# Agent attention and a filtered activation: weighted sums over uncentred x, the mean taken off afterwards

## The chip, the cores and the metric

The kernel runs on the eight cores of one Trainium2 chip. Each core has two of the sixteen images of the batch and all the weights; the cores exchange nothing. The time is that of the slowest core, in microseconds of device time. Five engines work in a core, each through its own queue in order: TensorE (PE; its weight loads are PEld), VectorE (DVE), ScalarE (ACT), GpSimd (POOL) and SyncE (SP, which here only starts DMAs). They wait for each other by semaphores.

## The reference, cut to what matters

The input x is (16, 512, 32, 32). Layer 0 normalises x by groups of 16 channels and adds agent attention to x; layer 1 normalises the sum again, upsamples it with a 12-tap filter, applies a leaky ReLU with a clamp, filters and subsamples, and adds. The change lies in the attention of layer 0:

```
x_flat = x.reshape(B, C, N).transpose(0, 2, 1)
k, v = kv[0], kv[1]          # kv = x_flat @ kv_w.T, by heads
agent_attn = softmax(einsum('bhad,bhnd->bhan', a, k) * scale)   # over the N = 1024 tokens
agg = einsum('bhan,bhnd->bhad', agent_attn, v)
```

There are 8 heads of 64 channels and 49 agents a head, so 392 rows of `agent_attn`; `a` are agents made from a pooled x by two small convolutions. Here `x_flat` is the normalised x, that is (x - mean) times rstd of its group.

## The kernel before, in words

The agents are multiplied into the key and query weights ahead of time (`fold_agents`), so that scores come straight from the normalised x. Every product of large matrices is done in three passes over high and low parts: a copy on ScalarE into a rounded type gives the high part, a subtraction on VectorE or GpSimd the low part (`mm3`: high x low, low x high, high x high). x lies in SBUF twice: `xn`, normalised, channels on the partitions, made by ScalarE ahead of the image; and `xT`, loaded already transposed from a second copy of the input, 8 tiles of 128 tokens by 512 channels, not normalised.

For one image the stage works through the 8 token tiles n in two rounds.

*Scores* (`k_scores`, `q_scores`, `turn_q`). For each tile TensorE makes the key scores (12 matmuls of 392 columns), then the query scores of the tile before, then four transposes of a finished query softmax. Around it ScalarE copies the next tile's high part of `xn` (`x_split`), copies the key scores out (`sT_copy`) and takes the query exponentials (`q_exp`); VectorE makes the low part (`x_rest`, L1266), the running maximum over tiles (`k_max`, L1408), and the query softmax's maximum and sum (`q_sub`, L1432 and L1433; `q_sum`, L1442); GpSimd multiplies by the reciprocal (`q_norm`, L825 to L835). Behind the last tile the running maximum is transposed (`turn_max`, L1828), reduced on VectorE (`k_max_end`), and spread to all partitions by TensorE (`spread_max`).

*Weighted sums* (`aggregate_x`). For each tile VectorE subtracts the maximum (`k_sub`, L1424), ScalarE takes the exponential (`k_exp`) and its high part (`p_split`), VectorE the low part (`p_rest`, L1484), and TensorE adds x times weights in four PSUM banks, 12 matmuls of 392 columns a tile (channel tiles of 128, three passes). GpSimd adds the weights over the tiles (`ksum_run`, L856). Behind the last tile ScalarE copies the four banks times rstd into `pxT` (`px_copy`), TensorE multiplies them by the value weights (`w_vT`, 16 small products, 32 instructions), sums `ksum_run` over partitions with a column of ones, and goes on to the agents' output matrices.

For the sums x must be centred: in the first score tile TensorE spreads the group means to all partitions (`spread_means`), ScalarE copies them out, and GpSimd subtracts them from each tile of `xT` in place (`x_center`, L813). In the second round ScalarE and VectorE or GpSimd then split each centred tile into a ring of three buffers (`xT_split` and `xT_rest`, L449), tiles 3, 5 and 7 on GpSimd (`POOL_XT`), the others on VectorE; the ring's buffers come free as TensorE finishes tiles (`px_step`). `px_copy` runs on ScalarE behind the four products; the value product waits for all four copies and goes through one quarter of the output after the other.

The order on each engine is the order of the Python code in that engine's block. SyncE starts the loads of `xT`: for image 0 in two halves, for image 1 in single tiles during layer 1 of image 0.

Every ScalarE copy made by the helper `copy` has L910 in the profile, every matmul but the transposes L1693.

Of the kernel before, what the change touches and what calls it, by code (L numbers as in the profile page):

```python
# [13 lines left out]
P = 128  # L14
# [149 lines left out]
POOL_XT = (3, 5, 7)  # L164
# [21 lines left out]
def build(nc, x, x_turned, wq, wk, wvT, pwT, projT, proj, w1T, w2T, dw_w, dw_b, bn_g, bn_b, bn_m, bn_v, pw_b,  # L186
          proj_b, enh1_b, enh2_b, bias, up_f, down_f, out, agent_dram, filt_dram, bias_dram, strip_up_dram, strip_dn_dram):
    with ExitStack() as ctx:
# [66 lines left out]
        pxT = part(NT * (C + AGS), CT, AGS)  # L255

# [7 lines left out]
        means = part(NT * (C + AGS) + 2 * C, C)  # L264
# [112 lines left out]
        xT_loaded, means_made, means_ready = [sem("xT_loaded0"), sem("xT_loaded1")], sem("means_made"), sem("means_ready")  # L377
        xT_ready = sem("xT_ready")
# [56 lines left out]
        def xT_ring(n, k):  # L435

            if n % 3 < 2:
                return reg_f[:, 2 * (n % 3) + k, :]
            return reg_y_r[:, 6 * AGS + HALF * k:6 * AGS + HALF * k + HALF]
# [7 lines left out]
        def xT_low_part(eng, n):  # L447

            return eng.tensor_tensor(xT_ring(n, 1), xT[:, n, :], xT_ring(n, 0).bitcast(F32), ALU.subtract)  # L449
# [220 lines left out]
        def _(pool):  # L670
# [137 lines left out]
            def image(b, ahead):  # L808
                def x_center(n):

                    pool.wait_ge(means_ready, b + 1)
                    pool.wait_ge(xT_loaded[n // (NT // 2)], 16 * (1 + b * NT // 2))
                    pool.tensor_tensor(xT[:, n, :], xT[:, n, :], means, ALU.subtract).then_inc(xT_ready, 1)  # L813
# [27 lines left out]
                for n in range(CT):  # L841
                    x_center(n)
                for n in range(NT - 1):
                    q_norm(n)
                    if 2 <= n < 2 + NT - CT:
                        x_center(CT - 2 + n)

                for k in range(1, NT):
                    if k in (1, 3, 5):
                        pool.wait_ge(xT_high, NT * b + k + 3)  # L850
                        xT_low_part(pool, k + 2).then_inc(xT_low[1], 1)
# [56 lines left out]
        def _(act):  # L908
# [85 lines left out]
            def image(b, ahead):  # L994
# [15 lines left out]
                def xT_split(n):  # L1010

                    act.wait_ge(xT_ready, NT * b + n + 1)
                    if n < 3:
                        act.wait_ge(sq_made, NT * b + (7 if n == 0 else 8))
                    else:
                        act.wait_ge(px_step, 7 * b + n - 2)
                    copy(xT_ring(n, 0), xT[:, n, :]).then_inc(xT_high, 1)

                def p_split(n):

                    act.wait_ge(kexp_ready, NT * b + n + 1)
                    if n == 1:

                        act.wait_ge(xT_ready, NT * (b + 1))
                    copy(pT_ring(n, 0), pT[:, n, :]).then_inc(p_high, 1)
# [12 lines left out]
                for n in range(NT):  # L1038
# [3 lines left out]
                    if n == 0:  # L1042

                        act.wait_ge(means_made, b + 1)
                        copy(means, psum[:, 4, :]).then_inc(means_ready, 1)
                    if n == NT - 1:
                        xT_split(0)
                    if n:
                        q_exp(n - 1)
                    if 3 <= n < NT - 1:  # L1050
                        qT_copy(n - 3)
                k_exp(0)
                p_split(0)
                qT_copy(4)
                xT_split(1)
                k_exp(1)
                p_split(1)
                for n in range(2, NT):
                    xT_split(n)
# [91 lines left out]
        def _(dve):  # L1151
# [252 lines left out]
            def image(b, ahead):  # L1404
# [49 lines left out]

                for n in range(NT):
# [4 lines left out]
                    if n == NT - 1:  # L1460
                        k_max_end()
# [14 lines left out]
                def xT_rest(n):  # L1476

                    dve.wait_ge(xT_high, NT * b + n + 1)
                    xT_low_part(dve, n).then_inc(xT_low[0], 1)

# [7 lines left out]
                xT_rest(0)  # L1488
# [5 lines left out]
                xT_rest(1)  # L1494
                p_rest(1)
                for n in range(2, NT):
                    if n + 1 < NT:
                        k_sub(n + 1)
                    if n in VECTOR_XT:
                        xT_rest(n)  # L1500
                    p_rest(n)
                    if n == 2:
                        q_sub(7)
# [4 lines left out]
                    if n == 5:  # L1508
                        qT_rest(6)
                qT_rest(7)  # L1510
# [12 lines left out]
                dve.reciprocal(krec[:], psum[0:PAIR, 1, 0:CT]).then_inc(krec_ready, 1)  # L1523
# [167 lines left out]
        def _(pe):  # L1691
# [121 lines left out]
            def image(b, ahead):  # L1813
# [46 lines left out]
                def aggregate_x(n):  # L1860
# [6 lines left out]
                    if n == 0:  # L1867

                        pe.wait_ge(means_ready, b + 1)
                        pe.wait_ge(g_low, 8 * (b + 1))  # L1870
                        pe.wait_ge(qsub_ready, NT * b + NT - 1)
                    for t in range(CT):
                        ts = slice(P * t, P * t + P)
                        ins = mm3(psum[:, PX_BANKS[t], 0:AGS], xT_ring(n, 0)[:, ts], xT_ring(n, 1)[:, ts],
# [36 lines left out]
                for n in range(NT):  # L1911
                    k_scores(n)
                    if n == 0:
                        spread_means()
# [236 lines left out]
```

## Time and profile before

| what | us |
|---|---|
| median of 3 runs (525.96 to 527.44) | 527.03 |
| profiled execution | 531.73 |
| its span, slowest core (core 0) | 530.0 |
| spans of the eight cores | 518.8 to 530.0 |
| TensorE busy in the span | 479.8 |
| VectorE, ScalarE, GpSimd busy | 332.0, 224.1, 209.6 |

Busy time is the time in which an engine had an instruction in work; the rest of the span it waited or issued. TensorE's matmuls overlap, so the difference of two starts says more than the duration of one. The granted clock is a share of TensorE's full speed. An idle time in brackets names the instruction whose end released the waiting one.

### The profile page before, as it was taken

Reading aid. Unit: us, or ns where it says so; the run is one execution under the profiler, and the core shown is the slowest. Engines: PE = TensorE matmul, PEld = TensorE weight load, DVE = VectorE, ACT = ScalarE, POOL = GpSimd, SP = SyncE. Lnnn points to the kernel's source line nnn. Section 1 sums busy time; section 2 is a strip of 40 time slices with the busy share of each in tenths; the row PEclk is TensorE's granted clock in tenths of the full one; section 3 lists DMA queues with packets and bytes.
Section 4 is the critical chain, followed back from the end, with each engine's and each line's share of the span. In section 5 each row is a group of like instructions: output and inputs, shape, how many; then the busy total and the mean of one; then the engine's idle time right before and its main releaser. Section 6 shows DMA issues by size and latency. Waiting matters only on the chain.

```text
span 530.0 us, 7806 instructions; the slowest of 8 cores (518.8 to 530.0 us)
## 1 busy us (share of the span) xinstructions
PE 479.8 (91%) x2667; PEld 413.2 (78%) x2667; DVE 332.0 (63%) x728; ACT 224.1 (42%) x398; POOL 209.6 (40%) x332
## 2 busy tenths in 40 slices
PE   0199999988999998989999999897999999999996
PEld 0165799877588886878889999887678887889996
DVE  4682457895542366888676557897532255856774
ACT  0240433474341033447775534284421024647763
POOL 7420054665053017946583043557043005523320
PEclk9998998999999998789999999999999999979998
DMA  7731595000110229546794200000110017457642
GB/s 181 235 132 51 156 347 123 1 1 18 37 28 6 75 60 267 171 125 177 199 265 122 77 17 1 1 1 1 50 33 5 0 41 218 131 136 208 180 134 79
DMA packets 41145, 54.20 MB, mean 102 GB/s; under 512 B 9537, under 2 KB 27741, under 8 KB 41107
## 3 DMA queue, kind: packets, MB, share of 16 engines
q1 hardware_dynamic: 29891, 34.14, 21.8%
q0 software_dynamic: 6016, 11.09, 8.8%
q10 hardware_dynamic: 5200, 8.48, 5.1%
q8 instruction: 21, 0.34, 0.3%
q14 instruction: 17, 0.14, 0.1%
HBM read 40.29 MB, written 11.72 MB: 98 GB/s over the span
## 4 chain that ended last, share of the span: by engine, by line
PE 72%; DVE 15%; POOL 4%; DMA 3%; ACT 3%; issue 2%; SPq 0%; DVEq 0%; POOLq 0%; ACTq 0%
PE psum L1693 69%; DVE reg_f_r L1572 2%; DVE reg_f_r L449 2%; PE psum L1896 2%; POOL reg_y L785 1%; DVE reg_a_r L1484 1%; DMA xin<-in_x 1%; DVE reg_a L1424 1%; DMA reg_a<-grid_scratch 1%; DVE reg_m_r L1484 1%; ACT reg_f_r L910 1%; ACT reg_a L910 1%; DVE x_r L1450 1%; DVE reg_y L1408 1%; DVE reg_y L1433 1%
## 5 line engine op out<-in xcount | busy, mean ns | idle before, releaser
L490 POOL DMA_DIRECT2D reg_a<-grid_scratch x94 | 56.4, 600 | 125.5 <-DMA grid_scratch<-reg_a 63.6
L1572 DVE TENSOR_TENSOR reg_f_r<-reg_a,reg_f_r 117x512 fp32r<-117x512 f32 x90 | 64.3, 715 | 42.9 <-ACT reg_f_r L910 42.7
L1122 ACT ACTIVATE reg_y<-psum 128x512 f32<-128x512 f32 x90 | 53.7, 596 | 63.2 <-PE psum L1693 63.2
L1693 PEld LDWEIGHTS psum<-op_dn,reg_y 128*128 128x128 f32 x512 | 70.9, 201 | 6.8 <-DVE reg_y L1607 1.1
L910 ACT ACTIVATE reg_f_r<-reg_a 117x512 fp32r<-117x512 f32 (+1 forms) x102 | 63.8, 625 | 18.2 <-DMA reg_a<-grid_scratch 8.1
L1693 PE MATMUL psum<-op_dn,reg_y 128*128 128x117 f32 (+5 forms) x512 | 70.4, 282 | 0.0
L1693 PE MATMUL psum<-reg_f_r,op_up 119*128 119x512 f32 x192 | 64.3, 446 | 6.0 <-DVE reg_f_r L1572 5.9
L1693 PE MATMUL psum<-reg_a_r,reg_f_r 128*128 128x392 f32 x264 | 65.0, 346 | 4.2 <-DVE reg_a_r L1484 2.8
L1693 PEld LDWEIGHTS psum<-reg_a_r,reg_f_r 128*128 128x128 f32 x264 | 48.4, 191 | 5.7 <-issue 4.4
L813 POOL TENSOR_TENSOR reg_a<-reg_a 128x512 f32<-128x512 f32 x16 | 24.4, 1536 | 59.4 <-ACT reg_a L910 59.4
L1693 PE MATMUL psum<-w_2T_hl_r,reg_y_r 128*128 128x512 f32 x128 | 44.3, 399 | 0.0
L1607 DVE TENSOR_SCALAR reg_y<-reg_y 128x512 f32<-128x512 f32 x90 | 42.1, 468 | 2.7 <-ACT reg_y L1122 2.6
L1693 PEld LDWEIGHTS psum<-reg_f_r,op_up 119*128 119x128 f32 x192 | 33.6, 201 | 12.6 <-DVE reg_f_r L1572 8.0
L1587 DVE TENSOR_TENSOR x<-psum,xin 128x512 f32<-128x512 f32 x16 | 11.1, 695 | 45.1 <-PE psum L1693 45.1
L871 POOL TENSOR_TENSOR xn_r<-reg_a,reg_y_r 128x512 fp32r<-128x512 f32 x16 | 22.4, 1408 | 35.9 <-DVE reg_a L1545 35.7
L1693 PE MATMUL psum<-reg_y_r,reg_f_r 128*128 128x392 f32 (+1 forms) x96 | 35.8, 373 | 0.0
L1693 PE MATMUL psum<-reg_m_r,reg_f_r 128*128 128x392 f32 x120 | 31.1, 351 | 3.4 <-DVE reg_m_r L1484 3.4
L1693 PE MATMUL psum<-reg_y_r,reg_a_r 128*128 128x512 f32 (+2 forms) x80 | 30.4, 384 | 0.0
L1693 PEld LDWEIGHTS psum<-reg_a,reg_y 128*128 128x128 f32 x208 | 28.0, 200 | 2.2 <-DVE reg_y L1607 0.5
L1693 PEld LDWEIGHTS psum<-w_2T_hl_r,reg_y_r 128*128 128x128 f32 x128 | 24.1, 188 | 5.5
L1693 PE MATMUL psum<-reg_a_r,reg_y_r 128*128 128x512 f32 (+1 forms) x88 | 27.8, 382 | 0.1
L1093 ACT ACTIVATE reg_a<-x,small 128x512 f32<-128x512 f32 x4 | 5.3, 1371 | 53.5 <-DVE small L1234 53.5
(207 smaller groups left out, 959.1 us busy)
## 6 DMA issues: line engine op xcount, KB each, us to landing
reg_a<-grid_scratch POOLq DMA_DIRECT2D x68, 117.0 KB, 3.9
reg_a<-grid_scratch SPq DMA_DIRECT2D x60, 117.0 KB
xin<-in_x SPq DMA_DIRECT2D x8, 512.0 KB, 7.2
grid_scratch<-reg_a SPq DMA_DIRECT2D x32, 128.0 KB, 3.0
out<-x SPq DMA_DIRECT2D x16, 256.0 KB
reg_a<-grid_scratch POOLq DMA_DIRECT2D x26, 110.0 KB, 2.9
reg_a<-grid_scratch SPq DMA_DIRECT2D x26, 110.0 KB
reg_a<-in_x_turned SPq DMA_DIRECT2D x2, 1024.0 KB, 13.2
```

The costliest lines, as they stand in the source:

```text
L449: return eng.tensor_tensor(xT_ring(n, 1), xT[:, n, :], xT_ring(n, 0).bitcast(F32), ALU.subtract)
L490: eng.dma_start(raw[0:rows * cols_, g % RAW, CELL * j:CELL * j + CELL], bass.AP(tensor=grid_dram.tensor, offset=cell(pair, k0, l0), ap=ste ...
L813: pool.tensor_tensor(xT[:, n, :], xT[:, n, :], means, ALU.subtract).then_inc(xT_ready, 1)
L871: pool.tensor_tensor(h1_lo[:, f, cs], h1_tmp[:, i % 2, :], h1_hi[:, f, cs].bitcast(F32), ALU.subtract)\
L910: return act.activation(out_, in_, ACT.Copy, scale=scale)
L1122: act.activation(ypt[:, s % RING, :], psum[:, 6 + s % 2, :], ACT.Prelu, alpha=SLOPE).then_inc(leaky_ready, 1)
L1484: dve.tensor_tensor(pT_ring(n, 1), pT[:, n, :], pT_ring(n, 0).bitcast(F32), ALU.subtract)\
L1572: dve.tensor_tensor(win_lo[0:WIN_N, s % 2, :], raw[0:WIN_N, (STEPS * b + s) % RAW, :], win_hi[0:WIN_N, s % 2, :].bitcast(F32), ALU.subtrac ...
L1587: dve.tensor_tensor(x2[:, t, cs], psum[:, (4 + i) % 8, :], xin[:, t, cs], ALU.add).then_inc(x2_ready, 1)
L1607: dve.tensor_scalar(y, y, CLAMP / ROOT2, -CLAMP / ROOT2, ALU.min, ALU.max).then_inc(y_ready, 1)
L1693: return pe.matmul(out_, lhsT, rhs, start=start, stop=stop, **kw)
L1896: ins = pe.transpose(psum[:, 4 + q % 2, CELL * k + P * c:CELL * k + P * c + P], x2n[:, c, at:at + P], ident[:])
```

## The change

- The means are no longer spread, copied and subtracted. The weighted sums run over x as it was loaded.
- x is split while the scores run. ScalarE copies tile n - 1 of `xT` behind the score copy of tile n; its high part goes into the columns of `xn` that the scores no longer need (a tile pair's 256 columns, once both its low parts are made), its low part replaces `xT` in place. No ring of three is left. GpSimd subtracts for tiles 0 to 4, one ahead of each `q_norm`; VectorE for tile 5 between `k_max` and `k_max_end`, and for tiles 6 and 7 behind `p_rest(2)` and `p_rest(3)`.
- `p_split` waits for its own ring of four (`px_step`), which the split of x had covered before.
- Behind the last sum TensorE spreads the column sums of `ksum_run` to all partitions (one fp32 product, 392 columns, into bank 1), and VectorE adds shift times them to each copied tile (shift is -mean times rstd).
- The value product goes by channel tiles: the products of tile k follow as soon as tile k is done. The sums for the reciprocal go to bank 3.

```diff
-POOL_XT = (3, 5, 7)
+POOL_XT = (0, 1, 2, 3, 4)
...
+        xT_all_lo = part(0, NT, C, of=reg_a_r)
...
-        def xT_ring(n, k):
...
+        def xT_hi(n):
+            return xn_r[:, :, P * n:P * n + P]
+        def xT_lo(n):
+            return xT_all_lo[:, n, :].rearrange("p (t s) -> p t s", t=CT)
...
-                def x_center(n):
-                    pool.wait_ge(means_ready, b + 1)
-                    pool.wait_ge(xT_loaded[n // (NT // 2)], 16 * (1 + b * NT // 2))
-                    pool.tensor_tensor(xT[:, n, :], xT[:, n, :], means, ALU.subtract).then_inc(xT_ready, 1)
+                def xT_rest(n):
+                    pool.wait_ge(xT_high, NT * b + n + 1)
+                    xT_low_part(pool, n).then_inc(xT_low[1], 1)
...
-                for n in range(CT):
-                    x_center(n)
                 for n in range(NT - 1):
+                    if n < len(POOL_XT):
+                        xT_rest(n)
                     q_norm(n)
-                    if 2 <= n < 2 + NT - CT:
-                        x_center(CT - 2 + n)
...
                 for k in range(1, NT):
-                    if k in (1, 3, 5):
-                        pool.wait_ge(xT_high, NT * b + k + 3)
-                        xT_low_part(pool, k + 2).then_inc(xT_low[1], 1)
...
                 def xT_split(n):
-                    act.wait_ge(xT_ready, NT * b + n + 1)
-                    if n < 3:
-                        act.wait_ge(sq_made, NT * b + (7 if n == 0 else 8))
-                    else:
-                        act.wait_ge(px_step, 7 * b + n - 2)
-                    copy(xT_ring(n, 0), xT[:, n, :]).then_inc(xT_high, 1)
+                    act.wait_ge(xT_loaded[n // (NT // 2)], 16 * (1 + b * NT // 2))
+                    act.wait_ge(x_low, NT * b + n // 2 * 2 + 2)
+                    copy(xT_hi(n), xT[:, n, :].rearrange("p (t s) -> p t s", t=CT)).then_inc(xT_high, 1)
...
                 def p_split(n):
...
-                    if n == 1:
-                        act.wait_ge(xT_ready, NT * (b + 1))
+                    if n == 0:
+                        act.wait_ge(sq_made, NT * b + NT - 1)
+                    if n >= 4:
+                        act.wait_ge(px_step, 7 * b + n - 3)
...
                     sT_copy(n)
-                    if n == 0:
-                        act.wait_ge(means_made, b + 1)
-                        copy(means, psum[:, 4, :]).then_inc(means_ready, 1)
-                    if n == NT - 1:
-                        xT_split(0)
+                    if n:
+                        xT_split(n - 1)
                     if n:
                         q_exp(n - 1)
...
+                xT_split(NT - 1)
                 k_exp(0)
                 p_split(0)
                 qT_copy(4)
-                xT_split(1)
...
                 for n in range(2, NT):
-                    xT_split(n)
                     k_exp(n)
...
                     if n == NT - 1:
+                        xT_rest(VECTOR_XT[0])
                         k_max_end()
...
                 k_sub(0)
-                xT_rest(0)
...
                 k_sub(2)
-                xT_rest(1)
...
-                    if n in VECTOR_XT:
-                        xT_rest(n)
                     p_rest(n)
+                    if n in (2, 3):
+                        xT_rest(VECTOR_XT[n - 1])
...
+                dve.wait_ge(ksum_spread, b + 1)
+                for t in range(4):
+                    dve.wait_ge(px_ready, 4 * b + t + 1)
+                    dve.scalar_tensor_tensor(pxT[:, t, :], psum[:, 1, 0:AGS], shift[0][:, t:t + 1], pxT[:, t, :],
+                                             ALU.mult, ALU.add).then_inc(px_centred, 1)
                 qT_rest(7)
...
-                def spread_means():
-                    pe.wait_ge(norm_ready, b + 1)
-                    pe.wait_ge(g_low, 8 * b + 5)
-                    for t in range(CT):
-                        ins = mm(psum[:, 4, P * t:P * t + P], gs[:, t, 0:1].broadcast_to([P, P]), ident[:], True, True)
-                    ins.then_inc(means_made, 1)
...
+                pe.wait_ge(ksum_run_ready, b + 1)
+                mm(psum[:, 1, 0:AGS], ones[:, 0:1].broadcast_to([P, P]), ksum_run, True, True).then_inc(ksum_spread, 1)
                 turn_q(7)
...
-                pe.wait_ge(px_ready, 4 * b + 4)
-                for t in range(4):
-                    for k in range(CT):
-                        ins = mm(psum[:, 0, PAIR * t:PAIR * t + PAIR], w_vT[:, k, P * t:P * t + P],
-                                 pxT[:, k, PAIR * t:PAIR * t + PAIR], k == 0, k == CT - 1)
-                ins.then_inc(agg_made, 1)
-                pe.wait_ge(ksum_run_ready, b + 1)
-                for t in range(4):
-                    ins = mm(psum[0:PAIR, 1, t:t + 1], ksum_run[:, PAIR * t:PAIR * t + PAIR], ones[:], True, True)
+                for k in range(CT):
+                    pe.wait_ge(px_centred, 4 * b + k + 1)
+                    for t in range(4):
+                        ins = mm(psum[:, 0, PAIR * t:PAIR * t + PAIR], w_vT[:, k, P * t:P * t + P],
+                                 pxT[:, k, PAIR * t:PAIR * t + PAIR], (k, t) == (0, 0), k == CT - 1, skip_group_check=True)
+                ins.then_inc(agg_made, 1)
+                pe.wait_ge(qsub_ready, NT * b + NT)
+                for t in range(4):
+                    ins = mm(psum[0:PAIR, 3, t:t + 1], ksum_run[:, PAIR * t:PAIR * t + PAIR], ones[:], True, True)
                 ins.then_inc(ksum_made, 1)
```

## Rows read from the trace of the kernel before

**Rows 1.** The page's part 4: shares of the chain of waits by engine.

```profile
PE 72%; DVE 15%; POOL 4%; DMA 3%; ACT 3%; issue 2%; SPq 0%; DVEq 0%; POOLq 0%; ACTq 0%
```

**Rows 2.** Busy time by stretch, image 1: us, busy (count) by engine, clock, DMA.

```profile
307.00:341.00 34.00, 33.98 (x199) 33.25 (x197) 24.66 (x42) 12.48 (x26) 15.60 (x19) 1.00 0.00 0
...
349.00:371.20 22.20, 19.02 (x104) 17.76 (x104) 17.95 (x29) 13.29 (x26) 15.57 (x16) 1.00 0.00 1
```

**Rows 3.** TensorE's timeline, image 1, from the last score tile: start, us, [idle before].

```profile
342.63 0.64 PE L1828 MATMUL psum<-ident,reg_y 128*98 128x128 f32 x4 [1.66 <-DVE reg_y L1408]
...
348.99 2.37 PE L1693 MATMUL psum<-reg_a_r,reg_f_r 128*128 128x392 f32 x12 [0.71 <-issue]
...
359.86 2.37 PE L1693 MATMUL psum<-reg_a_r,reg_f_r 128*128 128x392 f32 x12 [0.99 <-DVE reg_a_r L1484]
...
366.38 4.55 PE L1693 MATMUL psum<-reg_m_r,reg_f_r 128*128 128x392 f32 x24 [1.72 <-DVE reg_m_r L1484]
...
370.77 0.60 PE L1905 MATMUL psum<-ident,reg_y 128*128 128x128 f32 x4
...
371.61 3.81 PE L1693 MATMUL psum<-reg_a,w_vT 128*128 128x98 f32 x32 [0.24 <-ACT reg_a L910]
...
376.38 3.67 PE L1693 MATMUL psum<-w_p,agg 128*98 128x512 f32 x8 [0.35 <-DVE agg L1520]
```

**Rows 4.** The same timeline on core 7, image 1.

```profile
369.94 4.54 PE L1693 MATMUL psum<-reg_m_r,reg_f_r 128*128 128x392 f32 x24 [1.74 <-DVE reg_m_r L1484]
```

**Rows 5.** TensorE's timeline, image 1, second score tile.

```profile
309.01 1.05 PE L1693 MATMUL psum<-ident,gs 128*128 128x128 f32 x8
```

**Rows 6.** VectorE's timeline, image 1, score stage.

```profile
326.84 0.56 DVE L1408 TENSOR_TENSOR reg_y<-reg_y,reg_a 128x392 f32<-128x392 f32 x1
...
327.94 0.57 DVE L1432 TENSOR_REDUCE qmax<-psum 128x8 f32<-128x392 f32 x1 [0.53 <-DVE reg_y L1408]
...
331.72 1.64 DVE L1408 TENSOR_TENSOR reg_y<-reg_y,reg_a 128x392 f32<-128x392 f32 x1
```

**Rows 7.** GpSimd's timeline, image 1, score stage.

```profile
324.98 0.68 POOL L825 TENSOR_TENSOR reg_y<-reg_y,qsum 128x294 f32<-128x294 f32 x1 [2.14 <-DVE qsum L1444]
...
331.21 1.73 POOL L813 TENSOR_TENSOR reg_a<-reg_a 128x512 f32<-128x512 f32 x1
```

**Rows 8.** VectorE's timeline, image 1, behind the maximum.

```profile
345.70 0.56 DVE L1424 TENSOR_TENSOR reg_a<-reg_a,psum 128x392 f32<-128x392 f32 x1
...
346.18 1.76 DVE L449 TENSOR_TENSOR reg_f_r<-reg_a,reg_f_r 128x512 fp32r<-128x512 f32 x1
```

**Rows 9.** ScalarE's timeline, image 1, weighted sums and copies.

```profile
345.78 0.53 ACT L1008 ACTIVATE reg_y<-reg_y 128x392 f32<-128x392 f32 x1 [0.70 <-DVE reg_y L1433]
...
369.35 2.21 ACT L910 ACTIVATE reg_a<-psum,small 128x392 f32<-128x392 f32 x4 [4.72 <-PE psum L1693]
```

**Rows 10.** Groups by line and shape: count, busy us, mean ns, idle before.

```profile
L856 POOL TENSOR_TENSOR reg_y<-reg_y,reg_a 128x392 f32<-128x392 f32 x12 | 14.3, 1189 | 0.5
...
L449 DVE TENSOR_TENSOR reg_f_r<-reg_a,reg_f_r 128x512 fp32r<-128x512 f32 x8 | 9.5, 1184 | 0.0
...
L1424 DVE TENSOR_TENSOR reg_a<-reg_a,psum 128x392 f32<-128x392 f32 x16 | 8.8, 551 | 0.2
...
L1484 DVE TENSOR_TENSOR reg_m_r<-reg_a,reg_m_r 128x392 fp32r<-128x392 f32 x8 | 8.0, 1018 | 0.0
...
L1529 DVE SCALAR_TENSOR_TENSOR reg_a_r<-psum,krec,reg_f_r 98x512 fp32r<-98x512 f32 x8 | 6.0, 751 | 4.1 <-ACT reg_f_r L910 3.7
```

**Rows 11.** The transposed input on core 0: its second issue, then all landings.

```profile
59.80 0.72 SPq L576 DMA_DIRECT2D reg_a<-in_x_turned  x1
...
DMA to landing us min/median/max: 4.4/5.0/18.0
```

**Rows 12.** Busy time by stretch: score stage of image 0, then of image 1.

```profile
80.00:85.00 5.00, 5.00 (x28) 4.95 (x27) 3.39 (x8) 2.09 (x4) 2.04 (x4) 0.81 0.78 177
...
330.00:335.00 5.00, 5.00 (x31) 4.96 (x30) 4.70 (x7) 1.50 (x4) 2.94 (x4) 1.00 0.00 0
```

More of the change, by code:

```diff
@@ L262, in build @@
         x_ring = [reg_f[:, 0:2], reg_f[:, 2:4], part(NT * (C + AGS), 2, C, of=reg_a_r)]
-        means = part(NT * (C + AGS) + 2 * C, C)
         STRIP = 11272
@@ L376, in build @@
         ksub_ready, kexp_ready, ksum_run_ready, ksum_made = sem("ksub_ready"), sem("kexp_ready"), sem("ksum_run_ready"), sem("ksum_made")
-        xT_loaded, means_made, means_ready = [sem("xT_loaded0"), sem("xT_loaded1")], sem("means_made"), sem("means_ready")
-        xT_ready = sem("xT_ready")
+        xT_loaded, ksum_spread, px_centred = [sem("xT_loaded0"), sem("xT_loaded1")], sem("ksum_spread"), sem("px_centred")
         krec_ready = sem("krec_ready")
@@ L433, in ring @@
             return x_ring[n % 3][:, k, :].rearrange("p (t s) -> p t s", t=CT)
-        def xT_ring(n, k):
-            if n % 3 < 2:
-                return reg_f[:, 2 * (n % 3) + k, :]
-            return reg_y_r[:, 6 * AGS + HALF * k:6 * AGS + HALF * k + HALF]
+        def xT_hi(n):
+            return xn_r[:, :, P * n:P * n + P]
+        def xT_lo(n):
+            return xT_all_lo[:, n, :].rearrange("p (t s) -> p t s", t=CT)
         def pT_ring(n, k):
@@ L447, in xT_low_part @@
         def xT_low_part(eng, n):
-            return eng.tensor_tensor(xT_ring(n, 1), xT[:, n, :], xT_ring(n, 0).bitcast(F32), ALU.subtract)
+            return eng.tensor_tensor(xT_lo(n), xT[:, n, :].rearrange("p (t s) -> p t s", t=CT), xT_hi(n).bitcast(F32), ALU.subtract)
         def x2n_part(t, half):
@@ L1453, in qT_rest, with xT_rest @@
                     dve.tensor_tensor(low, src[32:64, FULL], low.bitcast(F32), ALU.subtract).then_inc(qT_low, 1)
+                def xT_rest(n):
+                    dve.wait_ge(xT_high, NT * b + n + 1)
+                    xT_low_part(dve, n).then_inc(xT_low[0], 1)
                 for n in range(NT):
@@ L1474, in image @@
                         qT_rest(n - 3)
-                def xT_rest(n):
-                    dve.wait_ge(xT_high, NT * b + n + 1)
-                    xT_low_part(dve, n).then_inc(xT_low[0], 1)
                 def p_rest(n):
@@ L1522, in image @@
                 dve.wait_ge(ksum_made, b + 1)
-                dve.reciprocal(krec[:], psum[0:PAIR, 1, 0:CT]).then_inc(krec_ready, 1)
+                dve.reciprocal(krec[:], psum[0:PAIR, 3, 0:CT]).then_inc(krec_ready, 1)
                 dve.wait_ge(krec_ready, b + 1)
@@ L1867, in aggregate_x @@
                     if n == 0:
-                        pe.wait_ge(means_ready, b + 1)
                         pe.wait_ge(g_low, 8 * (b + 1))
@@ L1872, in aggregate_x @@
                     for t in range(CT):
-                        ts = slice(P * t, P * t + P)
-                        ins = mm3(psum[:, PX_BANKS[t], 0:AGS], xT_ring(n, 0)[:, ts], xT_ring(n, 1)[:, ts],
+                        ins = mm3(psum[:, PX_BANKS[t], 0:AGS], xT_hi(n)[:, t, :], xT_lo(n)[:, t, :],
                                   pT_ring(n, 0), pT_ring(n, 1), n == 0, n == NT - 1)
@@ L1912, in image @@
                     k_scores(n)
-                    if n == 0:
-                        spread_means()
                     if n == NT - 1:
```

## The prediction, made before the changed kernel was run

> **What bounds the kernel now.** I read four views: the page's chain of waits, the busy times by stretch, TensorE's timeline through one image's attention, and the same timeline on another core. The chain is 72% TensorE and 15% VectorE [rows 1], so a change pays where TensorE waits for VectorE. The stretches of image 1 show where that is: in the score stage (307 to 341 us) TensorE is busy 33.98 of 34.00 us, in the weighted sums (349 to 371.2) only 19.02 of 22.20, while VectorE is busy 17.95 there [rows 2]. TensorE's timeline names the gaps [rows 3]: 1.66 us ahead of the four transposes of the maximum at 342.63, waiting for VectorE's running maximum; 0.71 ahead of the first weighted-sum tile at 348.99; then 0.99 and 1.72 in front of later tiles, each released by L1484 (p_rest, the low half of the weights). Call T the end of the weighted sums, where the transposes of row 370.77 start. From 348.99 to T are 21.78 us. The matmuls need 8 tiles of 2.2 (the last two take 366.38 to 370.77) and one set of transposes of 0.60: 18.2. So 3.6 us an image are waits. Core 7 has the 1.74 us gap in the same place [rows 4], as do the others, so the slowest core gains what core 0 gains. Image 0 has the same gaps some 241 us earlier.
>
> **The change, part by part** (times of image 1; image 0 where it differs).
>
> *Means off TensorE.* Eight matmul instructions behind the first score tile go; they start at 309.01 and take 1.05 with their overlap [rows 5], and the next tile starts at 309.82. In a stage with TensorE always busy this is 0.81 us, and all later scores move up by that. ScalarE's copy of the means goes too.
>
> *GpSimd's centring against its new splits.* Eight centrings of x (L813) go, five subtractions (xT_rest 0 to 4) come, one ahead of each q_norm in GpSimd's queue. Each needs ScalarE's copy, there long before, so it starts when the q_norm ahead of it ends. Their cost falls on VectorE: in the row where the running maximum k_max meets a centring that began at 331.21 and took 1.73, it takes 1.64; without one, 0.56 [rows 6, 7]. The old centrings met k_max(5) and k_max(6); the new splits follow q_norm(1) to q_norm(3) and meet k_max(4), k_max(5) and k_max(6): one meeting more, 1.08 us. How much gets through: VectorE's q_max at 327.94 had waited 0.53 [rows 6] for TensorE's third q tile; with TensorE 0.81 earlier and k_max(4) 1.08 longer it starts at 326.84 - 0.81 + 1.64 = 327.67, 0.27 earlier than before. Behind it VectorE runs without slack through tiles 5 to 7 (each k_max stretched, each iteration longer than TensorE's), so the running maximum ends, and the transposes at 342.63 start, 0.27 earlier, not 0.81. In image 0 this stage ran at a lower clock, so VectorE waits more for TensorE and loses less of the shift: I take 0.68, an estimate towards the full 0.81. Bounds: 0.81 earlier (no meeting) and 0.8 later (a second new meeting, at k_max(3)).
>
> *ScalarE's eight copies into the score stage.* ScalarE is busy 12.48 of 34.00 us there [rows 2], waiting for VectorE before every q_exp; seven copies of 0.6 go into those waits: nothing. If that cover were gone, 0.6 each. The eighth, xT_split(7), stands between q_exp(6) and k_exp(0) and is on the path (next part). VectorE's one split here, xT_rest(5), stands between k_max(7) and the reduction of the maximum, where VectorE has to wait for the four transposes (0.64 in rows 3) anyway: nothing, or 0.7 if GpSimd meets it.
>
> *From the maximum's transposes to the first weighted sum.* Before: 348.99 - 342.63 = 6.36. On that path VectorE's first k_sub, at 345.70, is followed by xT_rest(0), which takes 1.76 because the last centring holds it [rows 8]. Both go. After: q_exp(6) starts 3.15 behind the transposes, as at 345.78 [rows 9]; then in ScalarE's order q_exp 0.53, xT_split(7) 0.6, k_exp(0) 0.53, p_split(0) 0.53, then p_rest(0) 0.55 on VectorE, unheld: 5.9. So 0.45 less. Bounds: 1.0 less (xT_split(7) costs nothing; TensorE's own work ends about there), 0.2 more (p_rest(0) held).
>
> *The weighted sums.* VectorE's chain from k_sub(0) at 345.70 to the last p_rest, about 367.2, has no gap: 21.5 us. Of it, eight p_rest average 1.03 us though one alone takes 0.55, and five xT_rest, 0.68 alone, up to 1.76 [rows 8, 10]: some 5.7 us an image are waits for GpSimd. After the change three xT_rest are gone (1.9), and of GpSimd's work the three splits and the overhanging centring, 5.5 of some 16.5 us, so a third of the waits (1.9). The chain becomes 17.7 us; begun at 345.4, the last p_rest ends near 363.1. TensorE, begun at 342.36 + 5.9 = 348.3, needs 18.2: its last tile starts at 364.3, behind VectorE. So TensorE becomes the bound of this stage and waits only where VectorE is still short: p_rest(3), held up by xT_rest(6) and q_sub(7), ends near 355.7 when TensorE wants it at 355.3. I leave 0.5 for that: T = 348.3 + 18.2 + 0.5 = 367.0, the stage 18.7 instead of 21.78, 3.1 less. Bounds: 3.6 less (no wait), 0.4 less (rival 1 nearly whole).
>
> *The tail.* Behind T, before: ScalarE's four copies run from T - 1.42 to T + 0.79 [rows 9]; the value product starts at 371.61, T + 0.84, and runs 3.65 us. After: TensorE first spreads the column sums. That is one fp32 product of 392 columns; four of 512 columns take 3.67 [rows 3], so 0.92 x 392/512 = 0.70. Then VectorE adds shift times them to each copied tile. The trace has no such operation with 392 columns; its nearest are a scalar_tensor_tensor out of PSUM with 512 columns, 0.751, and a k_sub of 392 columns, 0.551 [rows 10]; scaled, the first gives 0.58. So the first centred tile is there at T + 0.70 + 0.1 + 0.58, the turn_q(7) transposes lie beside that, and the product, now by tiles, starts at T + 1.45. A tile's four products take 3.65/4 = 0.91, longer than the next centring, so TensorE does not wait again: it ends at T + 5.1 instead of T + 4.49. **0.6 us more.** Bounds 0.2 and 1.3. Moving the tail's qT_rest(7) behind the centrings costs nothing: it ends about T + 3.9, ahead of the value product. The reciprocal of the sums moves to another bank: nothing.
>
> *The input.* ScalarE now needs the transposed x in the first score tiles, not behind them. In image 0 its second half is issued at 59.80, and no landing on this tensor takes over 18.0 us [rows 11]: by 77.8, while the fifth copy is due near 90. Nothing, with 12 us in hand; if it came late, ScalarE's queue and with it x_split would stand still.
>
> **The sum.** Image 1: -0.27 - 0.45 - 3.1 + 0.6 = -3.2. Image 0: -0.68 - 0.45 - 3.1 + 0.6 = -3.6. Together **-6.8 us**. Nothing between the images or behind them is bound to a clock of its own there, so both shifts reach the end. The profiled execution took 531.73 us (span 530.0), 0.9% above the median of the runs, 527.03; I take the same microseconds off the median: **520.2 us**.
>
> **The rivals.**
> 1. *VectorE stays the bound of the weighted sums.* Each running sum of GpSimd (L856, 1.19 us [rows 10]) starts on the k_exp that p_split also waits for, so it can begin just ahead of each p_rest. Were every p_rest held for a whole sum, 8 x 1.19 = 9.5, the chain would be 17.7 - 3.8 + 9.5 = 23.4, T = 345.4 + 23.4 + 2.2 = 371.0, and with the tail's 0.6 each image ends 0.8 later, less what image 0's scores gain: about 528. For it: waits of this kind are in the trace. Against it: p_rest stands behind a k_sub and often a q step, so it comes late in the sum, and the mean wait so far is 0.48. The Trainium skill, "SBUF — State Buffer", section "SBUF: two separate sides", says that of a VectorE operation with two SBUF inputs and a GpSimd one that reads SBUF, whichever starts first holds a shared port pair for its whole instruction and the other blocks fully. By that rule the 9.5 is the ceiling, and the 1.64 of row 331.72 is such a case.
> 2. *The column sums come late.* TensorE now waits for them ahead of turn_q(7). If GpSimd ended them as late as before (about 369.9, just ahead of the old T), the gain of that stage would be spent there: about 526.5. Against it: what delayed them were the splits and centrings that go; by my schedule they end near 364.
> 3. *The granted clock falls (the slower side).* Image 0's score stage shows 0.81 of full speed for some 15 us, neither the 2.4 nor the 1.2 GHz level: 28 matmuls in 5 us against 31 at 1.00 [rows 12]. If the fuller TensorE brought that level to all of image 1's scores and sums and to image 0's sums, some 92 us of matmuls would take 31/28, 9.8 us more: 527.0 - 6.8 + 9.8 = 530. It decides against the change once about two thirds of that time is affected. Against it: TensorE is already busy 33.98 of 34 us in rows 2 at clock 1.00. The Trainium skill, "TensorE: Matmul & The Clock Gate", section "Seeing it yourself", describes a current limit that can hold all cores of a die at 13/16 of the clock, 0.81. Rows 12 agree with that figure in image 0 and show none of it in image 1; by the rule alone the result would be the 530 of this rival.
>
> **How the numbers follow.** Forecast 0.77, rival 1 0.09, rival 2 0.05, rival 3 0.09. The forecast's bounds, in us an image: scores -0.8 to +0.8, start -1.0 to +0.2, sums -3.6 to -0.4, tail +0.2 to +1.3; not all ends at once, so -10 to -3 for both images, 517 to 524. For 8 in 10 I go to 516.0 and 525.0, towards rivals 1 and 2. 0.3% is 1.6 us, about what a measurement of this kernel tells from no change: faster 0.79, within 0.12, slower 0.09.
>
> **What would show it.** Right: no matmul instructions on gs; k_max(4) stretched like k_max(5); the transposes of the maximum 0.3 to 0.7 earlier in each image; from them to the first sum 5.9; T 18.7 behind that; the value product starting near T + 1.45, its 32 instructions still 3.65. Wrong: L1484's successor releasing TensorE more than twice an image by over half a microsecond; GpSimd releasing the spread product; ScalarE waiting for the input DMA; a clock under 1.00 in 349 to 371.

## The result, and the profile of the changed kernel

Run side by side, the changed kernel took 522.87 us (median of 9 runs, 520.52 to 524.36) and the kernel before 529.34 (median of 9, the three runs of above among them). The ratio is 0.989, with a 95% interval of 0.9865 to 0.9914: 5.8 us faster (4.6 to 7.1). The forecast was 6.8 us less and 520.2 us, the range 516 to 525. In the next section a median is of all runs of a kernel, and a ratio leaves out the few slower executions that any of these kernels can have.

The page of the changed kernel: the span, the busy time of each engine with its share and instructions, and the shares of the chain of waits, as in [rows 1].

```profile
span 521.1 us, 7764 instructions; the slowest of 8 cores (512.9 to 521.1 us)
...
PE 477.0 (92%) x2655; PEld 410.5 (79%) x2655; DVE 327.6 (63%) x732; ACT 221.9 (43%) x396; POOL 192.2 (37%) x320
...
PE 73%; DVE 12%; DMA 4%; POOL 4%; issue 3%; ACT 3%; SPq 0%; DVEq 0%; POOLq 0%; ACTq 0%
```

VectorE's share of the chain fell from 15% to 12%. The busy times by stretch of image 1, as in [rows 2], say where. The columns are us, then busy (count) of TensorE, weight loads, VectorE, ScalarE, GpSimd, then clock and DMA.

```profile
301.20:336.70 35.50, 33.73 (x192) 32.52 (x191) 25.89 (x46) 15.94 (x32) 15.17 (x20) 1.00 0.00 0
342.60:361.20 18.60, 18.21 (x101) 17.48 (x102) 14.96 (x27) 9.88 (x20) 11.13 (x13) 1.00 0.00 1
```

The second row is the weighted sums: a stretch of 18.6 us instead of 22.2, with TensorE busy for nearly all of it. The first is the score stage, still 35.5 us long. TensorE's timeline of the same image, as in [rows 3] (start, us, instruction, idle time before and its releaser; all rows below are of core 0 and image 1 unless a core is named):

```profile
336.73 0.65 PE L1820 MATMUL psum<-ident,reg_y 128*98 128x128 f32 x4 [1.78 <-DVE reg_y L1396]
...
342.62 0.42 PE L1685 MATMUL psum<-reg_a_r,xn_r 128*128 128x392 f32 x1 [0.25 <-issue]
...
350.02 0.42 PE L1685 MATMUL psum<-reg_m_r,xn_r 128*128 128x392 f32 x1 [0.31 <-DVE reg_m_r L1473]
...
361.17 0.82 PE L1685 MATMUL psum<-reg_y,ones 128*128 128x392 f32 x2
361.83 0.60 PE L1886 MATMUL psum<-ident,reg_y 128*128 128x128 f32 x4
362.71 3.81 PE L1685 MATMUL psum<-reg_a,w_vT 128*128 128x98 f32 x32 [0.28 <-DVE reg_a L1500]
...
367.48 3.67 PE L1685 MATMUL psum<-w_p,agg 128*98 128x512 f32 x8 [0.35 <-DVE agg L1512]
```

From these starts an image falls into four parts. The first score tile starts at 301.20 (before: 306.79). The sums end at 361.17, where the product with `ones` begins.

| part of an image (us) | before | after | change | forecast |
|---|---|---|---|---|
| first score tile to maximum's transposes, image 1 | 35.84 | 35.53 | -0.31 | -0.27 |
| the same in image 0, clock 1.00 (core 3) | 35.82 | 35.56 | -0.26 | -0.68 |
| transposes to first weighted sum | 6.36 | 5.89 | -0.47 | -0.45 |
| weighted sums | 21.78 | 18.55 | -3.23 | -3.1 |
| end of sums to the agents' product (w_p) | 5.61 | 6.31 | +0.70 | +0.6 |

That is 3.3 us an image and 6.6 in all, at clock 1.00; after the change the four parts of both images add up to the same on all eight cores within 0.1 us. The profiled core 0 shows more, 8.9 us between the spans: 1.1 of it is the clock of image 0's score stage, which before ran at 0.81 for a while [rows 12], and 1.15 us lie ahead of image 0's scores and between the images, where the cores differ among themselves by several us in either kernel.

In the score stage 1.78 us of waiting stand ahead of the transposes, more than the 1.66 of before. VectorE's subtraction ahead of a running maximum (L1254, the low part of the next tile) and four running maxima, then the GpSimd row that goes with the first:

```profile
319.76 0.69 DVE L1254 TENSOR_TENSOR reg_a_r<-xn,reg_a_r 128x512 fp32r<-128x512 f32 x1
320.37 1.65 DVE L1396 TENSOR_TENSOR reg_y<-reg_y,reg_a 128x392 f32<-128x392 f32 x1
...
325.82 1.64 DVE L1396 TENSOR_TENSOR reg_y<-reg_y,reg_a 128x392 f32<-128x392 f32 x1
...
331.27 1.64 DVE L1396 TENSOR_TENSOR reg_y<-reg_y,reg_a 128x392 f32<-128x392 f32 x1
...
336.08 0.59 DVE L1396 TENSOR_TENSOR reg_y<-reg_y,reg_a 128x392 f32<-128x392 f32 x1
```

```profile
319.81 1.77 POOL L450 TENSOR_TENSOR reg_a_r<-reg_a,xn_r 128x512 fp32r<-128x512 f32 x1
```

Three of the four maxima take 1.64 or 1.65 instead of 0.56 to 0.59, as the forecast said. GpSimd's split runs until 321.58 and the maximum that began at 320.37 ends 0.44 behind it: its 1.08 us more look like time in which it stood still. The split is held in its turn: it begins 0.05 behind VectorE's subtraction and takes 1.77, where the same split takes 1.28 when it meets nothing (e5 below).

### The profile page after: what moved, and what is told of

It reads as the page before. It is cut to its first block, busy times and chain, and to the rows that moved or that the text cites. A ratio compares the mean times of both kernels' runs of the same rounds, so it can differ in the third digit from the quotient of the medians.

```text
span 521.1 us, 7764 instructions; the slowest of 8 cores (512.9 to 521.1 us)
## 1 busy us (share of the span) xinstructions
PE 477.0 (92%) x2655; PEld 410.5 (79%) x2655; DVE 327.6 (63%) x732; ACT 221.9 (43%) x396; POOL 192.2 (37%) x320
## 4 chain that ended last, share of the span: by engine, by line
PE 73%; DVE 12%; DMA 4%; POOL 4%; issue 3%; ACT 3%; SPq 0%; DVEq 0%; POOLq 0%; ACTq 0%
PE psum L1685 70%; DVE reg_f_r L1564 2%; PE psum L1877 2%; POOL reg_y L786 1%; DVE reg_y L1396 1%; DMA xin<-in_x 1%; DMA reg_a<-grid_scratch 1%; ACT reg_f_r L905 1%; DVE reg_y L1421 1%; DVE qmax L1420 1%; DVE reg_a L1412 1%; DMA reg_y<-agent_scratch 1%; DVE reg_y L1599 1%; DMA agent_scratch<-reg_m 1%; POOL reg_m L757 1%
## 5 line engine op out<-in xcount | busy, mean ns | idle before, releaser
L905 ACT ACTIVATE reg_f_r<-reg_a 117x512 fp32r<-117x512 f32 x90 | 56.2, 624 | 9.4 <-DMA reg_a<-grid_scratch 7.2
L1685 PE MATMUL psum<-reg_a_r,reg_f_r 128*128 128x392 f32 x192 | 49.9, 341 | 0.0
L450 POOL TENSOR_TENSOR reg_a_r<-reg_a,xn_r 128x512 fp32r<-128x512 f32 x10 | 15.6, 1562 | 62.8 <-ACT xn_r L905 62.8
L1685 PEld LDWEIGHTS psum<-reg_a_r,reg_f_r 128*128 128x128 f32 x192 | 35.2, 188 | 0.0
L1685 PE MATMUL psum<-reg_a_r 128*128 128x392 f32 x96 | 27.5, 340 | 0.0
L1003 ACT ACTIVATE reg_y<-reg_y 128x392 f32<-128x392 f32 x16 | 8.5, 532 | 43.1 <-DVE reg_y L1421 43.1
```

The costliest lines, as they stand in the source:

```text
L450: return eng.tensor_tensor(xT_lo(n), xT[:, n, :].rearrange("p (t s) -> p t s", t=CT), xT_hi(n).bitcast(F32), ALU.subtract)
L905: return act.activation(out_, in_, ACT.Copy, scale=scale)
L1003: act.activation(qp[:, n % 2, :], qp[:, n % 2, :], ACT.Exp).then_inc(qexp_ready, 1)
L1685: return pe.matmul(out_, lhsT, rhs, start=start, stop=stop, **kw)
```

## The experiments

Each run was given two theories beforehand. For e1 they are: A, the prediction's, the gain is the split of x leaving the weighted sums, where VectorE was the bound; B, it is the means leaving, because their centrings held VectorE in the scores. The edits are cut to what matters. "The changed kernel" below is the one profiled above; the kernel before took 528.61 us in the runs of e1 to e4 and 527.83 in those of e5 to e8.

**e1, the means alone taken out of the kernel before.**

```diff
-                for n in range(CT):
-                    x_center(n)
                 for n in range(NT - 1):
                     q_norm(n)
-                    if 2 <= n < 2 + NT - CT:
-                        x_center(CT - 2 + n)
...
-                    if n == 0:
-                        spread_means()
...
```

> The kernel before without the means: no spreading, no copy of them, no centring on GpSimd (so the sums run over uncentred x and the mean is not taken off at all); the split of x stays where it was, in the weighted sums. Before, an image takes 35.83 us from its first score tile to the transposes of the maximum (turn_max), 6.36 to the first weighted sum, 21.78 for the sums, 5.61 to the agents' output product. Theory A (the gain of the change is the split leaving the sums, as the prediction's sum has it): scores 0.8 shorter, start 0.1, sums 0.5 shorter for the overhanging centring alone, 1.4 an image, the whole 2.8 us faster than before. Rival B (the centrings held VectorE's running maximum, and with them gone the whole wait of 1.66 us ahead of turn_max goes too): scores 33.5 to 33.7, sums still 21 or more, 3 us an image, 6 us faster: as fast as the change itself.

Measured: 522.45 us, ratio 0.9885 (0.9865 to 0.9906), as fast as the change itself. TensorE's timeline of image 1, whose score stage starts at 301.09:

```profile
334.61 0.64 PE L1811 MATMUL psum<-ident,reg_y 128*98 128x128 f32 x4 [0.22 <-DVE reg_y L1391]
...
340.07 2.37 PE L1676 MATMUL psum<-reg_a_r,reg_f_r 128*128 128x392 f32 x12
...
350.94 2.38 PE L1676 MATMUL psum<-reg_a_r,reg_f_r 128*128 128x392 f32 x12 [1.01 <-DVE reg_a_r L1467]
...
357.48 4.56 PE L1676 MATMUL psum<-reg_m_r,reg_f_r 128*128 128x392 f32 x24 [1.75 <-DVE reg_m_r L1467]
361.88 0.60 PE L1887 MATMUL psum<-ident,reg_y 128*128 128x128 f32 x4
```

Scores 33.52, as rival B said: 2.3 less, for 0.81 of matmuls and the whole wait of 1.66 less the 0.22 that is left. The start is 5.46, 0.9 less. The sums are 21.81, with the waits of before, so the 0.5 that theory A took off them is not there. For this run B's numbers hold and A's do not: without the means 3.2 us an image go in the scores and at the start. For the change itself A holds: a like sum comes from the weighted sums, and 2.0 of the 2.3 us in the scores are given back, because GpSimd's new splits meet the maxima as the centrings did. Against e1, moving the split is worth 3.2 in the sums and costs 2.0 in the scores and 0.4 at the start, and taking the mean off afterwards, which e1 leaves out, costs 0.7 in the tail: from first score tile to agents' product 66.28 us against e1's 66.40.

**e2, the splits of GpSimd earlier in its queue, behind a wait.**

```diff
                     pool.wait_ge(xT_high, NT * b + n + 1)
+                    if n:
+                        pool.wait_ge(qsub_ready, NT * b + n + 1)
...
+                xT_rest(0)
                 for n in range(NT - 1):
-                    if n < len(POOL_XT):
-                        xT_rest(n)
+                    if n + 1 < len(POOL_XT):
+                        xT_rest(n + 1)
                     q_norm(n)
```

> The changed kernel with GpSimd's splits 1 to 4 each one place earlier in its queue (ahead of q_norm(n-1)) and held until VectorE's q_sub(n), so that none runs beside a running maximum. Changed kernel: scores 35.54 us, turn_max waits 1.78 for VectorE, three k_max take 1.64. Theory A (a k_max that meets a GpSimd split is held, and VectorE thereby ends the score stage): every k_max 0.56 to 0.7, turn_max's wait under 0.4, scores 33.9 to 34.4, so 1.2 to 1.6 an image and 2.4 to 3.2 us in all less than the changed kernel; the rest of the image as before. Rival B (VectorE is late for its other reasons: it waits for TensorE's q tile and ScalarE's exponential in turn): scores 35.3 or more, under 0.5 us in all.

Measured: 521.35 us, ratio 0.9859 (0.9831 to 0.9887); scores 34.50, 1.0 less than the changed kernel, between the theories. No maximum takes over 1.04 and the wait ahead of the transposes of the maximum is down to 0.12, but GpSimd's timeline shows what took its place:

```profile
323.70 1.29 POOL L450 TENSOR_TENSOR reg_a_r<-reg_a,xn_r 128x512 fp32r<-128x512 f32 x1 [1.91 <-DVE reg_y L1424]
324.94 0.68 POOL L827 TENSOR_TENSOR reg_y<-reg_y,qsum 128x294 f32<-128x294 f32 x1
325.58 0.83 POOL L833 TENSOR_TENSOR reg_y<-reg_y,qsum 128x90 f32<-128x90 f32 x1
326.38 0.74 POOL L837 TENSOR_TENSOR reg_y<-reg_y,qsum 128x128 f32<-128x128 f32 x1
```

q_norm's three parts stand behind the split, 0.7 us late, and now they meet VectorE (0.83 and 0.74 instead of 0.34 and 0.42). TensorE's transposes of the query softmax wait for them; the longest such wait in this stage reads `[0.57 <-POOL reg_y L837]`.

**e5, the same order, released by the running maximum itself.**

```diff
...
+                    if n:
+                        pool.wait_ge(kmax_step, (NT - 2) * b + n + 1)
...
                     if n < NT - 1:
-                        link(ins)
+                        ins.then_inc(kmax_step, 1)
+                        dve.wait_ge(kmax_step, (NT - 2) * b + n)
```

> As the run that spaced GpSimd's splits, but each split is let go as soon as VectorE's running maximum of its tile has ended (a count of its own on k_max), not a q_sub later, so that q_norm behind it is ready before TensorE's transposes want it. There the scores took 34.50 us: no k_max over 1.04, but TensorE waited for GpSimd's q_norm ahead of the transposes; the kernel before without the means had 33.52. Theory A (both waits are the split's place in GpSimd's queue): scores 33.5 to 33.9, so 1.6 to 2.0 us an image and 3.2 to 4.0 in all less than the changed kernel. Rival B (q_sub and q_norm meet the split now, and the hold only moves to them): scores 34.3 or more, no better than the later release.

Measured: 518.07 us, ratio 0.9822 (0.9795 to 0.9849). GpSimd's split and the q_norm behind it, then VectorE's maximum of that tile, then TensorE's transposes of the maximum:

```profile
321.31 1.28 POOL L451 TENSOR_TENSOR reg_a_r<-reg_a,xn_r 128x512 fp32r<-128x512 f32 x1 [1.17 <-DVE reg_y L1400]
323.52 0.68 POOL L828 TENSOR_TENSOR reg_y<-reg_y,qsum 128x294 f32<-128x294 f32 x1 [0.92 <-DVE qsum L1437]
```

```profile
320.61 0.56 DVE L1400 TENSOR_TENSOR reg_y<-reg_y,reg_a 128x392 f32<-128x392 f32 x1
```

```profile
330.09 0.64 PE L1825 MATMUL psum<-ident,reg_y 128*98 128x128 f32 x4 [0.22 <-DVE reg_y L1400]
```

The split lies between the maximum and the q_norm, which waits for VectorE's sum again and for nothing of its own engine. Scores 33.51, as in e1, where no centring and no split runs beside them: the same splits on the same engine, 2.0 us an image less. No maximum takes over 0.70 any more, and the wait of 1.78 is down to 0.22, what e1 has too. Theory A holds: the meetings are the cause of the wait beyond these 0.22.

**e3, the column sums spread ahead of the last tile.**

```diff
                 for n in range(NT):
+                    if n == NT - 1:
+                        pe.wait_ge(ksum_run_ready, b + 1)
+                        mm(psum[:, 1, 0:AGS], ones[:, 0:1].broadcast_to([P, P]), ksum_run, True, True).then_inc(ksum_spread, 1)
                     aggregate_x(n)
...
-                pe.wait_ge(ksum_run_ready, b + 1)
-                mm(psum[:, 1, 0:AGS], ones[:, 0:1].broadcast_to([P, P]), ksum_run, True, True).then_inc(ksum_spread, 1)
```

> The changed kernel with the product that spreads the column sums ahead of the last tile's weighted sums instead of behind them. Changed kernel: value product starts 1.54 us behind the last sum, the agents' product 6.31 (6.38 in image 0). Theory A (of the tail's 0.7 us, 0.66 is the product itself and the rest a chain spread, centring, value product in which TensorE waits): the sums end 0.66 later, the value product starts 0.5 to 0.6 behind them, so 0.3 to 0.4 an image and 0.6 to 0.8 us in all less. Rival B (the copies of ScalarE set the start): value product 1.2 or more behind the sums, the whole 0.3 to 0.6 us slower than the changed kernel.

Measured: 521.97 us, ratio 0.9873 (0.9847 to 0.99), too near the changed kernel's 0.989 to tell by the time. TensorE's timeline tells it:

```profile
354.19 0.82 PE L1685 MATMUL psum<-reg_y,ones 128*128 128x392 f32 x2
...
357.00 0.60 PE L1886 MATMUL psum<-ident,reg_y 128*128 128x128 f32 x4
357.43 3.71 PE L1685 MATMUL psum<-reg_a,w_vT 128*128 128x98 f32 x32
...
362.11 3.25 PE L1685 MATMUL psum<-w_p,agg 128*98 128x512 f32 x7 [0.35 <-DVE agg L1512]
```

The value product follows the transposes with no wait, 0.43 behind the last sum instead of 1.54. The agents' product comes 5.11 behind it; with the sums 0.66 longer (19.19) the image is 0.55 us shorter. Theory A, with some more than it expected.

**e4, the value product in the old order.**

```diff
-                for k in range(CT):
-                    pe.wait_ge(px_centred, 4 * b + k + 1)
-                    for t in range(4):
+                pe.wait_ge(px_centred, 4 * b + 4)
+                for t in range(4):
+                    for k in range(CT):
...
```

> The changed kernel with the value product as it was: all four tiles awaited, one quarter of the output after the other. Theory A (the product by tiles hides three of four centrings, so that the tail costs 0.7 and not more): the value product starts when the last centring ends, 1.6 us later an image (3.1 behind the last sum), 3.2 us slower in all than the changed kernel, the agents' product 7.9 behind the last sum. Rival B (the order of the product does not matter, the stage is held by something else): under 0.5 us in all.

Measured: 526.67 us, ratio 0.9974 (0.9954 to 0.9994), 4.4 us above the changed kernel by the ratios. In image 1 the product starts 3.14 behind the last sum and the agents' product 7.92, as theory A said. On the cores whose clock stays at 1.00 both images together are 3.1 to 3.2 us longer, as it said; what lies beyond that comes with a fall of the clock on the other cores (last section).

**e6, ScalarE's last copy of x behind p_split(0).**

```diff
-                xT_split(NT - 1)
                 k_exp(0)
                 p_split(0)
                 qT_copy(4)
+                xT_split(NT - 1)
```

> The changed kernel with ScalarE's copy of the last x tile (xT_split(7)) moved from ahead of k_exp(0) to behind p_split(0). Changed kernel: first weighted sum 5.89 us behind the transposes of the maximum. Theory A (ScalarE's chain q_exp, xT_split, k_exp, p_split sets the first sum; TensorE's own work of 5.46 us ends just ahead): 5.46 to 5.55, 0.35 to 0.43 an image, 0.7 to 0.9 us in all less than the changed kernel, unless the second tile then waits. Rival B (VectorE's k_sub sets it): 5.8 or more, nothing.

Measured: 522.29 us, ratio 0.9881 (0.9858 to 0.9904), again too small a step for the time. TensorE's timeline:

```profile
336.52 0.65 PE L1820 MATMUL psum<-ident,reg_y 128*98 128x128 f32 x4 [1.78 <-DVE reg_y L1396]
...
341.56 0.60 PE L1886 MATMUL psum<-ident,reg_y 128*128 128x128 f32 x4
341.99 0.42 PE L1685 MATMUL psum<-reg_a_r,xn_r 128*128 128x392 f32 x1
```

The first weighted sum follows the transposes with no wait, 5.47 behind those of the maximum instead of 5.89. Theory A: 0.43 an image.

**e8, without the running sums.**

```diff
-                    ins = pool.tensor_tensor(ksum_run, pT[:, 0, :] if k == 1 else ksum_run, pT[:, k, :], ALU.add)
-                    if k < NT - 1:
-                        link(ins)
+                    if k == NT - 1:
+                        ins = pool.tensor_tensor(ksum_run, pT[:, k, :], ones[:, 0:1].broadcast_to([P, AGS]), ALU.add)
```

> The changed kernel without GpSimd's running sums of the weights but for one operation at the end (the sums of weights and the column sums are not computed). The prediction's first rival said that each p_rest could be held for a whole running sum and VectorE stay the bound. Changed kernel: sums 18.53 us from the first to the end, of them about 0.4 in waits for p_rest. Theory A (TensorE is the bound of the sums now): only these waits go, 18.0 to 18.3, 0.4 to 1.0 us in all. Rival B (VectorE, held by the sums, still sets the stage): 17.7 or less, over 1.6 us in all.

Measured: 519.27 us, ratio 0.9843 (0.9822 to 0.9864), 2.5 us less than the changed kernel by the ratios and 1.8 by the trace. TensorE's timeline, first sum and end of the sums:

```profile
339.36 0.41 PE L1684 MATMUL psum<-reg_a_r,xn_r 128*128 128x392 f32 x1 [0.26 <-issue]
...
357.01 0.82 PE L1684 MATMUL psum<-reg_y,ones 128*128 128x392 f32 x2
```

17.65 us, below theory A's range and at rival B's number, so the time alone speaks for B. The gaps between matmul starts tell more. In the changed kernel three tiles start late, by 0.55, 0.27 and some 0.05 us with the slower first matmul behind each gap, 0.87 in all; here none does. So 17.65 is TensorE's own time and the rest was waits for p_rest, as A says, but twice what it took them for. VectorE does not set the stage as rival B has it: in the changed kernel it ends its last p_rest at 357.95, 3.2 us ahead of the end of the sums. Where it is held shows in its xT_rest(6), first in the changed kernel, then here:

```profile
346.33 1.52 DVE L450 TENSOR_TENSOR reg_a_r<-reg_a,xn_r 128x512 fp32r<-128x512 f32 x1
```

```profile
342.93 0.69 DVE L450 TENSOR_TENSOR reg_a_r<-reg_a,xn_r 128x512 fp32r<-128x512 f32 x1
```

Beside a running sum it takes 0.83 more, and p_rest(3) behind it, 0.56 in both, starts 0.98 later after the first sum than here.

**e7, the three improvements at once** (e5, e3 and e6).

> The changed kernel with three edits at once: GpSimd's splits released by the running maximum, the column sums spread ahead of the last tile, ScalarE's last copy of x behind p_split(0). By the single pieces: scores 33.5 to 33.9 instead of 35.54, start 5.46 to 5.55 instead of 5.89, from the first sum to the agents' product 24.30 instead of 24.85: 2.5 to 3.0 us an image, 5.0 to 6.0 us in all less than the changed kernel, and about 2.1% less than the kernel before. Rival: TensorE's earlier start of the sums is lost to waits for p_rest in them (VectorE begins the sums no earlier than its own chain), then under 4 us in all.

Measured: 515.65 us, ratio 0.977 (0.9745 to 0.9794): 12.1 us faster than the kernel before, 6.3 faster than the change by the ratios. TensorE's timeline:

```profile
328.66 0.64 PE L1825 MATMUL psum<-ident,reg_y 128*98 128x128 f32 x4 [0.22 <-DVE reg_y L1400]
...
334.13 0.42 PE L1690 MATMUL psum<-reg_a_r,xn_r 128*128 128x392 f32 x1
...
341.52 0.42 PE L1690 MATMUL psum<-reg_m_r,xn_r 128*128 128x392 f32 x1 [0.26 <-DVE reg_m_r L1478]
...
350.50 0.82 PE L1690 MATMUL psum<-reg_y,ones 128*128 128x392 f32 x2
...
353.75 3.71 PE L1690 MATMUL psum<-reg_a,w_vT 128*128 128x98 f32 x32
...
358.43 3.68 PE L1690 MATMUL psum<-w_p,agg 128*98 128x512 f32 x8 [0.35 <-DVE agg L1517]
```

Scores 33.52, start 5.47, and 24.30 from the first sum to the agents' product: each piece as it was alone, 3.0 us an image, the upper end of what was expected. The rival falls, since the sums take 19.19 as in e3.

## Why the prediction held, and which of its steps did not

*Forecast and cause.* The forecast of 6.8 us lies within the measured 4.6 to 7.1, and its mechanism is the one the trace shows: the sums became TensorE's, and the four parts came within 0.15 us in image 1. The predicted 520.2 was taken off a median of 527.03; in the runs side by side the kernel before had 529.34, which is most of the 2.7 us by which the time stands higher.

*Means and running maximum.* That k_max(4) would be held like the next two was right, and so was 0.27 for image 1. Two steps missed. The term for image 0, -0.68 for a lower clock, measured -0.26 at clock 1.00: the lower clock it counts on did not come, since in the changed kernel the stage is 35.55 to 35.58 on every core, all at 1.00. What the shift would be at 0.81 no run shows. Whether that clock belongs to the kernel before or to that one execution stays open as well: its one trace has a clock under 1.00 there on six cores, none of the nine other traces has it on any. And the bound "0.81 earlier (no meeting)" was wrong: it freed TensorE of its matmuls, but let the held maxima of tiles 5 and 6 stand. Without any meeting the stage is 2.3 shorter (e1, e5). The prediction counted two meetings before and three after, and priced only the difference; what taking away all of them is worth, it missed.

*The start.* 5.89 for 5.9, and e6 shows xT_split(7) on the path, as the sum had it. The bound of -1.0, where TensorE's own work ends, comes out as -0.9: 5.47 in e6.

*The sums.* The stage measured 18.55 for 18.7 by two errors that cancel: TensorE needs 17.65, not 18.2, and the waits are 0.9, not 0.5. In e8 a tile without a break before it takes 2.14 from start to start, not the 2.2 of [rows 3], which holds a slower first matmul, and the transposes take 0.39, not the 0.60 that is their duration. That 18.55 came so near 18.7 is luck; that TensorE became the bound is not.

*The tail.* 0.70 for 0.6: the value product starts at 1.54 instead of 1.45, and its 32 instructions still take 3.65 to the next start. The centring was taken as 0.58 from a 512-column row [rows 10] and four of them run in 2.23, 0.56 each; the spread took 0.66 for 0.70. The handovers between the engines make up the rest: VectorE starts 0.20 behind the spread's end, for 0.1 in the sum.

*The rivals.* The first, VectorE as the bound, did not come about, but its mechanism, a VectorE operation held by a running sum, is what is left: 0.9 us an image in the sums (e8), by the rows there most of it through xT_rest(6) and not at the p_rest that the rival names. The Trainium skill, "SBUF — State Buffer", section "SBUF: two separate sides", has it that a VectorE operation with two SBUF inputs and a GpSimd one that reads SBUF lock each other out for a whole instruction; the 1.64 beside a split and 0.56 between two splits (e5) agree, and so does the split's own 1.77 for 1.28 behind VectorE's subtraction. The second fell: GpSimd's sums end at 357.5, 3.6 us ahead of the spread. The third fell as well: the granted clock is 1.00 in the scores and the sums of both images on all cores.

## What to carry to other kernels

When an operation on a second engine stretches one on the critical engine, price its removal and not only its addition: here that hold was worth 2 us an image, beside the 3.2 that the change gained in the sums. Work moved to an idle engine should be released by the event that makes room for it, here the end of the maximum that it must not meet (e5); its place in the queue alone let it meet three maxima. A release that comes a step too late delays what stands behind it in the queue (e2). Where the end time cannot tell half a microsecond, the same stage on eight cores can.

## What the runs showed of the hardware

In e4 TensorE waited 1.97 or 1.98 us ahead of the value product of image 0 on every core, and 1.88 or 1.89 in image 1. In image 0 the product then took 5.41 us on five of the eight cores and 3.8 on three; in image 1 it took 5.44 on one of the five and 3.8 on the other seven. The timeline and the clock by stretch on core 3, then the timeline on core 7:

```profile
122.06 5.41 PE L1685 MATMUL psum<-reg_a,w_vT 128*128 128x98 f32 x32 [1.97 <-DVE reg_a L1500]
```

```profile
124.00:126.50 2.50, 2.50 (x14) 2.50 (x13) 0.00 (x0) 0.00 (x0) 0.00 (x0) 0.50 0.00 0
```

```profile
126.38 3.78 PE L1685 MATMUL psum<-reg_a,w_vT 128*128 128x98 f32 x32 [1.97 <-DVE reg_a L1500]
```

Core 3 ran that stretch at 0.50 of full speed, the 1.2 GHz level, after the weighted sums at 1.00, the product that spreads the column sums, the transposes and the wait; core 7 did the same work with the same wait and kept its clock. Each such fall costs 1.6 us. Against the changed kernel's trace both images together are 3.1 to 3.2 us longer on the cores without one, 4.8 to 4.9 on those with one and 6.4 on the core with two. Why the clock falls on some cores and not on others was not settled.
